# Band mixing and layer 0 joined without a barrier, with lifts over eight row pairs

### Which function is being tuned?

```python
def _L0_conv_ref(x, w_approx, w_detail, dense_kernel, dense_bias):
...
    for _ in range(LEVEL):
        ll, lh, hl, hh = lifting_step_fwd(curr)
...
    ll_out = jnp.einsum('bhwi,ioxy->bhwo', curr, w_approx)
    lh_out = jnp.einsum('bhwc,co->bhwo', lh_deep, w_detail[..., 0])
...
    for i in reversed(range(LEVEL)):
        curr = lifting_step_inv(curr, lh, hl, hh)
    res = jnp.einsum('bhwi,io->bhwo', x, dense_kernel) + dense_bias
    return jax.nn.gelu(curr + res)
```

### What does the change do?

The barrier between mixing and layer 0 goes (five phases an image instead of six). A lift step covers eight row pairs instead of four and is written out instead of looped: nine steps, the first of seven pairs, the last two of four, each waiting for the group of mixing that completes its rows; the temporary `lift` doubles to 512 elements. Layer 0 takes its sixteenths of the image in the order 1 to 15, 0 (`chunk_at`), since sixteenth 0 needs row 0, which is finished last. POOL's loop over chunks is written out; it waits for the lifts that a chunk needs (`lifts_for`) and so begins during mixing. ACT makes the high parts of the first two row sets between its last stores of mixing. PE waits for the last of these stores before its first product. The product for the folded bias moves to the start of mixing, as does the sum that takes it. The fetches of layer 1's weights that overwrite R1 are shifted by one buffer, to follow the new order.

```diff
@@ -273,9 +273,23 @@
                   (cbias[:], conv_bias), (cq[:], codes_t), (c32, codes), (cv32, conv)]
         CHUNKS = 16
         NST = 12
-        LIFTS = 70
+        LIFTS = 43
         HALVES = 32
         AHEAD = HALVES + 4
+
+        def chunk_at(place):
+
+            return (place + 1) * 2048 if not isinstance(place, int) else (place + 1) % CHUNKS * 2048
+
+        LIFTED = [(1, 7, 1, 6)] + [(8 * g, 8, 8 * g - 1, 8) for g in range(1, 7)] + [(56, 4, 55, 4), (60, 4, 59, 4)]
+        LIFT_MIXED = [2 * g + 2 for g in range(7)] + [15, 16]
+
+        def lifts_for(c):
+
+            if c in (0, CHUNKS - 1):
+                return LIFTS
+            last = 4 * c + 4
+            return 4 * (1 + next(i for i, (k, n, _, _) in enumerate(LIFTED) if k <= last < k + n))
 
         def st_base(b, layer):
             return (b * 4 + layer) * NST
...
+                    sp.wait_ge(s_si, b * 32 + (8 * j + 14 if j < 3 else 32))
                     past(sp)
                     fetch(j)
-                barrier(sp, b, 2)
+                barrier(sp, b, 1)
 
                 sp.wait_ge(s_at, b * 8 + 8)
                 past(sp)
...
@@ -576,6 +589,9 @@
 
                 turn_bands(0)
                 turn_bands(1)
+                pe.wait_ge(s_folded, 2 * b + 1)
+                past(pe)
+                pe.matmul(bank(7)[:, 2:3], dn[:], nb, start=True, stop=True).then_inc(s_fold, 1)
                 for g in range(16):
                     pe.wait_ge(s_mb, b * 16 + g + 1)
                     pe.wait_ge(s_mo, b * 16 + g + 1)
...
@@ -589,8 +605,6 @@
                     if g < 14:
                         turn_bands(g + 2)
 
-                pe.matmul(bank(7)[:, 2:3], dn[:], nb, start=True, stop=True).then_inc(s_fold, 1)
-                barrier(pe, b, 1)
 
 
                 def product(n, m, at, first=False):
...
                         elif not first:
                             row_dft(c - 1, 3, 1 - u)
 
                 pe.wait_ge(s_folded, 2 * b + 2)
+                past(pe)
+                pe.wait_ge(s_mo, 2 + b * 16 + 16)
+                past(pe)
                 for m in range(2):
-                    product(b * 64 + m, m, (m * 512, b * 32), True)
+                    product(b * 64 + m, m, (chunk_at(0) + m * 512, b * 32), True)
                 layer0_steps(0, 0, True, False)
                 layer0_steps(1, 1, False, False)
                 with pe.Fori(1, CHUNKS // 2 - 1) as c2:
...
@@ -945,6 +962,10 @@
                     act.wait_ge(s_mm, n + 1)
                     act.activation(R1[:, ds(at, 512)], bank(2 + u), ACT.Copy).then_inc(s_mo, 1)
 
+                def rows_high(n, u):
+                    act.wait_ge(s_si, n + 1)
+                    act.activation(syn_hi[u], syn, ACT.Copy).then_inc(s_sh, 1)
+
                 normalise_bands(b * 16, 0)
                 with act.Fori(0, 7) as g:
                     for u in range(2):
@@ -952,18 +973,15 @@
                         normalise_bands(n + 1, 1 - u)
                         store_bands(n, (2 * g + u) * 512, u)
                 normalise_bands(b * 16 + 15, 1)
+                rows_high(b * 32, 0)
                 store_bands(b * 16 + 14, 14 * 512, 0)
+                rows_high(b * 32 + 1, 1)
                 store_bands(b * 16 + 15, 15 * 512, 1)
-                barrier(act, b, 1)
 
 
                 def gelu(n, m):
                     act.wait_ge(s_l0, n + 1)
                     act.activation(bank(m), bank(m), ACT.Gelu_apprx_tanh, bias=fb).then_inc(s_g, 1)
-
-                def rows_high(n, u):
-                    act.wait_ge(s_si, n + 1)
-                    act.activation(syn_hi[u], syn, ACT.Copy).then_inc(s_sh, 1)
 
                 def copies(c, last):
...
                                        ACT.Copy).then_inc(s_xth, 1)
 
                 act.wait_ge(s_folded, 2 * b + 2)
-                rows_high(b * 32, 0)
-                rows_high(b * 32 + 1, 1)
+                past(act)
                 gelu(b * 64, 0)
                 with act.Fori(0, CHUNKS // 2 - 1) as c2:
                     for u in range(2):
                         copies(2 * c2 + u, False)
                 copies(CHUNKS - 2, False)
                 copies(CHUNKS - 1, True)
-                barrier(act, b, 2)
+                barrier(act, b, 1)
...
@@ -1297,27 +1314,25 @@
                                              ALU.mult, ALU.add).then_inc(s_lf, 1)
 
 
-                dve.wait_ge(s_mo, 2 + b * 16 + 1)
-                lift_step(0, 1, 3, 0, -0.25)
-                lift_step(2, 1, 2, 1, 0.5)
-                with dve.Fori(1, 16) as g:
-                    dve.wait_ge(s_mo, 2 + b * 16 + g + 1)
-                    lift_step(g * 4, g * 4, 4, 0, -0.25)
-                    lift_step(2 + g * 4, g * 4 - 1, 4, 1, 0.5)
-                lift_row(64, 0, 0, -0.25)
-                lift_row(66, 63, 1, 0.5)
-                lift_row(68, 0, 1, 0.5)
-                dve.wait_ge(s_lf, 2 + b * LIFTS + 68)
-                dve.tensor_copy(R1[:, P * C:P * C + C], R1[:, 0:C])
                 dve.wait_ge(s_fold, b + 1)
+                past(dve)
                 dve.tensor_tensor(fb, bank(7)[:, 2:3], dbias[:], ALU.add).then_inc(s_folded, 1)
-                barrier(dve, b, 1)
-
+                for i, (ke, ne, ko, no) in enumerate(LIFTED):
+                    dve.wait_ge(s_mo, 2 + b * 16 + LIFT_MIXED[i])
+                    past(dve)
+                    lift_step(4 * i, ke, ne, 0, -0.25)
+                    lift_step(4 * i + 2, ko, no, 1, 0.5)
+                lift_row(36, 0, 0, -0.25)
+                lift_row(38, 63, 1, 0.5)
+                lift_row(40, 0, 1, 0.5)
+                dve.wait_ge(s_lf, 2 + b * LIFTS + 38)
+                dve.tensor_copy(R1[:, P * C:P * C + C], R1[:, 0:C]).then_inc(s_lf, 1)
 
                 def store_dft(c, u, half):
 
                     part = bank(6 + u).rearrange("p (k s n) -> p k s n", s=2, n=32)[:, :, half, :]
-                    dst = SCR[:, ds(c * 256, 256)].rearrange("p (k n) -> p k n", n=32)
+                    place = (c + 1) * 256 if not isinstance(c, int) else (c + 1) % CHUNKS * 256
+                    dst = SCR[:, ds(place, 256)].rearrange("p (k n) -> p k n", n=32)
                     if half == 0:
                         dve.wait_ge(s_fa, (b * CHUNKS + c) * 4 + 6)
                         dve.tensor_copy(dst, part).then_inc(s_fah, 1)
...
                         past(dve)
-                        dve.tensor_tensor(x1b[m % 2], bank(m), X[:, ds(c * 2048 + m * 512, 512)],
+                        dve.tensor_tensor(x1b[m % 2], bank(m), X[:, ds(chunk_at(c) + m * 512, 512)],
                                           ALU.add).then_inc(s_x1, 1)
                         if not (first and m == 0):
                             transpose_low(n - 1, m - 1)
...
-                with dve.Fori(1, CHUNKS // 2) as c2:
+                with dve.Fori(1, CHUNKS // 2 - 1) as c2:
                     for u in range(2):
                         layer0_sums(2 * c2 + u, u, False)
+                layer0_sums(CHUNKS - 2, 0, False)
+                layer0_sums(CHUNKS - 1, 1, False)
                 transpose_low(b * 64 + 63, 3)
                 store_dft(CHUNKS - 1, 1, 0)
                 store_dft(CHUNKS - 1, 1, 1)
...
             barrier(pool, 0, 0)
 
             def image(b, last):
-                barrier(pool, b, 1)
 
 
                 def interpolate(n, at, u):
-                    a = R1[:, ds(at, 256)].rearrange("p (k o) -> p k o", o=C)
-                    a1 = R1[:, ds(at + C, 256)].rearrange("p (k o) -> p k o", o=C)
+                    a = R1[:, at:at + 256].rearrange("p (k o) -> p k o", o=C)
+                    a1 = R1[:, at + C:at + C + 256].rearrange("p (k o) -> p k o", o=C)
                     pool.tensor_tensor(syn[:, :, 0, :], a, a, ALU.add)
                     pool.tensor_tensor(syn[:, :, 1, :], a, a1, ALU.add).then_inc(s_si, 1)
 
@@ -1569,15 +1585,20 @@
                     pool.wait_ge(s_sy, n + 1)
                     past(pool)
 
-                interpolate(b * 32, 0, 0)
-                interpolate(b * 32 + 1, 256, 1)
-                with pool.Fori(0, CHUNKS - 1) as c:
+                for u in range(2):
+                    pool.wait_ge(s_bst[u], 16 * 8 * (b + 1))
+                    past(pool)
+                for place in range(CHUNKS):
+                    c = (place + 1) % CHUNKS
+                    if place < 2 or lifts_for(c) != lifts_for((c - 1) % CHUNKS):
+                        pool.wait_ge(s_lf, 2 + b * LIFTS + lifts_for(c))
+                        past(pool)
                     for u in range(2):
-                        interpolate((b * CHUNKS + c) * 2 + u + 2, c * 512 + 512 + 256 * u, u)
+                        interpolate((b * CHUNKS + place) * 2 + u, c * 512 + 256 * u, u)
+                barrier(pool, b, 1)
                 barrier(pool, b, 2)
+                pool.tensor_scalar(idy, id32[:], YSCALE, None, ALU.mult).then_inc(s_iy, 1)
                 barrier(pool, b, 3)
```

(47 more changed lines are left out.)

### What does the profiler show before the change?

One profiled execution on the slowest core, in us unless ns is written; L12 is line 12 of the kernel. 1 busy time (PEld: TensorE's weight loads), 2 busy tenths in 40 slices (PEclk: granted clock), 3 DMA queues, 4 the chain that ended last, 5 costly groups with the idle time before them and its releaser, 6 DMA issues. The chain is left out here.

```text
span 8420.9 us, 210816 instructions
## 1 busy us (share of the span) xinstructions
PE 7655.7 (91%) x65872; PEld 4001.3 (48%) x65872; DVE 7156.1 (85%) x15691; ACT 5682.9 (67%) x9634; POOL 3289.4 (39%) x2964
## 2 busy tenths in 40 slices
PE   3789998899989999899989999899998899988999
PEld 2543456434563345633456334563355533555334
DVE  7779897798878988799877998779987799887984
ACT  3659747696467964679546895468945599455982
POOL 5414453144432444324433344423444244541430
PEclk6889999899999999899998999999999899998999
DMA  7100161002610035100451005410053100630002
GB/s 193 58 27 2 47 168 37 22 2 67 165 38 5 2 86 145 41 2 2 102 130 41 2 2 120 114 39 2 2 139 97 37 2 8 149 85 32 1 6 76
DMA packets 1039417, 483.06 MB, mean 57 GB/s; under 512 B 738944, under 2 KB 1004384, under 8 KB 1028192
## 3 DMA queue, kind: packets, MB, share of 16 engines
q1 hardware_dynamic: 1038432, 470.73, 21.2%
HBM read 295.29 MB, written 175.37 MB: 56 GB/s over the span
## 5 line engine op out<-in xcount | busy, mean ns | idle before, releaser
L768 PE MATMUL PS<-score_hi,R 64*128 64x512 f16 x8192 | 1576.4, 383 | 3.1 <-DVE negsharp L1440 3.0
L1440 DVE CUSTOM_DVE_ANT_0 R<-PS,SCR 128x512 f32<-128x512 f32 x2048 | 1320.6, 685 | 11.4 <-PE PS L768 6.1
L1040 ACT ACTIVATE SCR<-SCR,negsharp 128x512 fp8e4<-128x512 f32 x2048 | 1329.2, 710 | 0.0
L1040 ACT ACTIVATE SCR<-R,negsharp 128x512 fp8e4<-128x512 f32 x2048 | 1328.7, 710 | 0.1
L1440 DVE CUSTOM_DVE_ANT_0 SCR<-PS,SCR 128x512 f32<-128x512 f32 x2048 | 1320.4, 685 | 6.0 <-PE PS L768 3.2
L1588 POOL TENSOR_TENSOR R<-X,tiny 128x1024 f16<-128x1024 f32 x240 | 455.0, 1896 | 2173.7 <-PE PS L768 2173.7
L899 ACT ACTIVATE R<-PS 128x512 f32<-128x512 f32 x512 | 305.9, 598 | 1234.8 <-PE PS L528 1207.7
L494 PE MATMUL PS<-R,conv_hi 128*128 128x512 f16 x3072 | 1017.0, 385 | 48.5 <-POOL R L1539 48.5
L1102 DVE BATCH_NORM_STATS2 bnst<-X 128x6 f32<-128x512 f32 x1536 | 999.6, 685 | 13.7 <-ACT X L862 6.1
L798 PE MATMUL PS<-R,code_hi 128*64 128x512 fp8e4 x4096 | 827.1, 400 | 11.6 <-DVE X L1447 11.0
L768 PEld LDWEIGHTS PS<-score_hi,R 64*128 64x128 f16 x8192 | 397.4, 94 | 865.2 <-DVE negsharp L1440 416.2
(11 more groups left out here) (196 smaller groups left out, 16454.9 us busy)
## 6 DMA issues: line engine op xcount, KB each, us to landing
SCR<-x SPq DMA_DIRECT2D x450, 352.0 KB, 4.5
out<-R SPq DMA_DIRECT2D x256, 512.0 KB, 3.2
R<-mode_halves SPq DMA_DIRECT2D x48, 1024.0 KB, 4.8
row_bands<-SCR SPq DMA_DIRECT2D x120, 256.0 KB, 4.3
R<-row_bands SPq DMA_DIRECT2D x48, 512.0 KB, 6.2
SCR<-mode_halves SPq DMA_DIRECT2D x16, 1024.0 KB, 5.9
R<-x SPq DMA_DIRECT2D x30, 352.0 KB, 4.6
R<-modes SPq DMA_DIRECT2D x8, 1024.0 KB, 8.0
```

Of the source, the lines that this page charges most:

```text
L768: t = pe.matmul(bank(2 * (k % 3) + q), left[c % 2][rows, pix], table[rows, :], start=i == 0, stop=i == 2)
L1040: act.activation(OH[k % 3][t2].bitcast(F8), sharp[(2 * k + t2) % 16], ACT.Exp, bias=negsharp[:, k % 8, t2:t2 + 1], scale=-1.0, saturate=Fa ...
L1440: dve.tensor_tensor_reduce(sharp[(2 * k + t2) % 16], bank(2 * (k % 3) + t2), code_bias, -SHARP, FAR, ALU.add, ALU.min, negsharp[:, k % 8, ...
```

### How fast was the old version?

| | |
|---|---|
| time, median of 3 runs | 8434.53 us (8419.6 to 8437.65) |
| the profiled execution's own time | 8422.69 us |
| its span in the trace | 8420.9 us |
| busy PE / DVE / ACT / POOL | 91% / 85% / 67% / 39% |
| mean granted TensorE clock | 0.939 of full |

### Did it help?

New time over old: 0.9889, so faster.

| | before | after |
|---|---|---|
| time, median | 8431.1 us (8419.6 to 8437.65, 4 runs) | 8336.49 us (8331.14 to 8346.21, 4 runs) |
| ratio to before | 1 | 0.9889, 95% interval 0.9875 to 0.9903 |
| the profiled execution's own time | 8422.69 us | 8346.21 us |
| its span | 8420.9 us | 8344.4 us |

The kernel is 94.6 us (1.1%) faster, 82 to 105 us by the interval. The two profiled executions differ by 76.5 us: that of before lies 8.4 us under its median, that of after 9.7 us over. Made again later, the change took 8338.32 us beside 8425.22 us, 87 us less.

A forecast was written before the change was run, and what follows sets the result against it. The prediction took DVE's lifts lagging behind mixing, then POOL's late interpolation, to bound the start of layer 0. Saving 12.7 us an image, 8 x 12.7 = 102 us off 8434.5, gave 8333 us, range 8314 to 8362.

The forecast's parts named there:

- What bounded the stage: Start of layer 0: DVE's lifts take 2.49 us against mixing's 2.0 us a group, and only then does POOL interpolate.
- The last store of mixing slips by 2.2 us: End of mixing: ACT's second copy waits for POOL, so its last store moves from 1312.2 to 1314.4.
- Behind that store four lifts and six short ones take 3.5 us: Tail after mixing: lifts of 2.0 and 1.5 us end at 1318.0; DVE's first sum comes there instead of 1330.7.
- PE idles 3 us only, so it keeps full clock: PE before layer 0's first product: idle about 3 us instead of 14.6, so full clock was expected.
- The rest of layer 0 keeps its pace: Layer 0 after its start: PE busy 130.26 of 133 us, POOL 72.97, so no change of pace.
- The strongest way to the other side: Layer 0's 512 steps: new waits of 0.24 us each cost 123 us, kernel about 8455 us; chance of slower 0.02.
- The sum of 102 us: Whole kernel: 12.7 us saved in each of 8 images, taken off 8434.5 us, giving 8333 us.

### Why was the prediction right in its total and wrong in two of its steps?

The main cause of the outcome: layer 0 opens 9.9 us earlier in each image. Its first sum (DVE's first addition of X to layer 0's result) comes 44.5 us after mixing starts instead of 54.5 us (means of eight images, from the traces), since DVE's lifts no longer lag behind mixing and the first rows of layer 0 are ready when the lifts end. With the new lifts alone in the old kernel the time was 8388.7 us beside 8424.9 us; with all the rest and the old lifts it was 8395.2 us. In the stretch from the start of mixing to the last sum these two give 5.7 and 3.5 us an image, the whole change 9.5 us. What the missing barrier, the new order and the early rows give each by itself was not measured.

- *What bounded the stage: lifts of 2.49 us a group behind mixing at 2.1 us, then late interpolation.* Right. The wait of PE before the dense product fell from 116.0 to 29.6 us. But the lag came from DVE's loop and not from the narrow lifts: in the changed kernel four-pair lifts in the loop open layer 0 at 49.2 us (8395.2 us in all), and the same lifts written out follow mixing at 2.12 us a step and open it at 43.0 us (8318.1 us, beside 8338.3 us for the change).
- *The last store of mixing slips by 2.2 us, since ACT must wait for POOL.* Nearly: from 35.5 to 38.4 us after the start of mixing, 2.9 us. It cost nothing, since DVE was later still: with that store moved ahead of ACT's wait PE started earlier, and the first sum stayed at 44.5 us.
- *Behind that store four lifts and six short ones take 3.5 us, and the first sum comes 12.7 us earlier.* This is the step that failed. It let the last store set the start of this tail and put the cost of POOL's work beside DVE's lifts at nothing. The first sum came 9.9 us earlier. In the second image it followed the last store by 5.8 us (1311.4 to 1317.2). The four lifts and six short ones took 3.9 us of them (1313.4 to 1317.2); for the 1.9 us before, DVE was still at the lifts of the groups before. It was late for two reasons. The last eight-pair step can begin only behind the store of its second group, and from there 8.2 us of lifts follow without a wait, as the new lifts alone in the old kernel show. And POOL's first rows run beside these lifts: six operations took 0.83 to 1.53 us instead of 0.42 and 0.69 us, 3.4 us more in sum. When POOL's work was moved to the middle of mixing, the slow operations moved there (1.53 us beside POOL), the tail ran at 0.42 us an operation, and the first sum came at 41.1 us. The Trainium skill (SBUF — State Buffer, Who interferes with whom) says that a VectorE instruction with two SBUF inputs contends with a GpSimd instruction that reads SBUF, and that one with at most one does not, outside the two-port modes. The traces agree: the lifts read two operands in SBUF and were slowed, while of layer 0's sums, which read PSUM and SBUF, 360 overlap work of POOL in the trace of the change and none takes more than 0.69 us.
- *PE idles 3 us only, so it keeps full clock.* Wrong: it idled 3.72 us and ran at a granted clock of 0.53 until 1318. The first sum did not feel it: its gelu was done at 1315.3, and DVE came at 1317.2. Three of the eight images still lost 1.6 us in the stage (134.9 instead of 133.3 us). There full clock was back for the second product (1.10 us in the first image), PE then waited 1.95 us for DVE's first sum, and the third product ran at half clock:

```profile
290.02 1.10 PE L616 MATMUL PS<-X,dnf 128*128 128x512 f32 x2
...
293.51 1.08 PE L647 MATMUL PS<-id,SCR 128*128 128x128 f32 x4 [1.95 <-DVE SCR L1357]
294.38 1.92 PE L616 MATMUL PS<-X,dnf 128*128 128x512 f32 x2
```

- *The rest of layer 0 keeps its pace, new order and POOL's written-out loop included.* Right: PE 128.8 against 130.3 us busy of 133, POOL 72.4 against 73.0, and 8.49 us for four steps in either trace. The strongest way to the other side, new waits of 0.24 us in each of the 512 steps, did not come.
- *The sum of 102 us, from 8434.5 to 8333 us.* The traced stretch gives 76 us (80 in the second trace of the change), the medians 94.6 us, and 87 us when both kernels were run again. The point of 8333 us against 8336.5 us is thus closer than its terms deserve, and part of that is luck. The start was 2.8 us an image too optimistic (22 us), and 8434.5 us was the median of three runs; all 24 runs of the kernel before have a median of 8425.6 us. The two profiled executions lie 8.4 us under and 9.7 us over their medians. What moved the untraced executions was not seen. In the traces, what moves whole images is the stage behind layer 0: the same work took 127.9 us at a granted clock of 0.81 and 134.0 us at 0.76. The Trainium skill (TensorE: Matmul & The Clock Gate, What's actually happening) says that the point where the clock rises changes from run to run of the same kernel; the traces agree, between the two traces of the change (in the first image the second product took 1.10 us in one and 1.91 us in the other) and from image to image of one execution.

The clock behind layer 0 also hid what two further kernels won or kept at the start. With ACT's last store of mixing moved ahead of its wait for POOL, the start was the same, but the stage behind took 132.0 us instead of 129.3, and the kernel 8368.4 us instead of 8336.5. With POOL's rows in mid-mixing the start was 3.4 us an image better, 27 us in all, and the kernel took 8334.7 us: layer 0 took 0.9 us an image more and the stage behind 1.2 us. Why that clock returned later in them is open.

### What carries over to other kernels?

When stages are joined, look for what still ends last. Here it was the chain on VectorE, so an earlier store or an earlier TensorE won nothing, and an instruction loop with a few short operations in it is the first place to look: its turns cost 0.49 us of 2.49, and writing out the same four-pair lifts opened layer 0 6.1 us earlier in each image. Written out, four pairs a step opened layer 0 at 43.0 us and eight at 44.4 us. Work that is moved forward onto GpSimd is not free for a VectorE chain that reads two operands in SBUF; put it where VectorE has slack. Judge a change of a few microseconds a stage by that stage in the trace, since TensorE's clock in the stages behind can move the total by more.

### What did the runs show of the hardware that was not expected?

- VectorE's `tensor_tensor` and `scalar_tensor_tensor` with both inputs in SBUF took up to 1.53 us instead of 0.69 us (512 elements) and 1.40 us instead of 0.42 us (256 elements) beside GpSimd; GpSimd's own operations went from 1.15 to as much as 1.55 us.
- TensorE's clock after a wait, by the time of the next dense product (two matmuls, 1.02 to 1.12 us at full clock, 1.9 to 2.07 us at half), second image of each kernel. In the change, 3.72 us of waiting were followed by 2.07 us, with four pairs written out 3.14 us by 2.07 us and 1.44 us by 1.02 us, with the last store first 0.92 us by 1.12 us and 6.25 us by 1.92 us, with the first rows in mid-mixing 2.81 us by 1.54 us. In the first image of the change 1.95 us were followed by 1.92 us.
- A swap of two instructions on ScalarE that left the first sum where it was made the kernel 32 us slower by the medians; in the traces 21 us of it (8 x 2.7) lie in a stage that the swap doesn't touch.
